# Another order of the linear-attention steps on all engines, in a two-layer transformer kernel

**Trace summary.** The page is one execution under the profiler, slowest core; times in us unless marked ns, Lnnn a source line. Parts: engine busy times, 40 slices in busy tenths (PEclk is TensorE's granted clock), DMA queues, the critical chain, the costliest instruction groups (busy, mean ns, idle before and its releaser), DMA issues.

```text
span 274.2 us, 5536 instructions; the slowest of 8 cores (271.2 to 274.2 us)
## 1 busy us (share of the span) xinstructions
PE 230.0 (84%) x2103; PEld 160.0 (58%) x2103; DVE 209.1 (76%) x490; ACT 140.5 (51%) x270; POOL 107.1 (39%) x108
## 2 busy tenths in 40 slices
PE   1779979989896887458959889999987999899993
PEld 0433343333343663136547587877876889788992
DVE  7777777899987799887588977778884776577554
ACT  2437756788875647535556524455432342542320
POOL 6704272000011102789989787777774000100000
PEclk9999988999999999968999979999999999999998
DMA  5889800000000000000000000000000000000000
GB/s 127 235 216 247 260 9 1 4 1 3 3 1 2 2 0 0 0 1 2 0 2 0 1 2 2 0 2 2 2 0 2 2 5 0 0 0 22 0 2 19
DMA packets 9961, 8.10 MB, mean 30 GB/s; under 512 B 3600, under 2 KB 8784, under 8 KB 9936
## 3 DMA queue, kind: packets, MB, share of 16 engines
q1 hardware_dynamic: 9504, 7.74, 10.7%
q10 hardware_dynamic: 432, 0.02, 0.1%
HBM read 7.46 MB, written 0.26 MB: 28 GB/s over the span
## 4 chain that ended last, share of the span: by engine, by line
PE 49%; DVE 21%; POOL 11%; ACT 7%; issue 6%; DMA 2%; SPq 1%; ACTq 0%; DVEq 0%
PE bank L1095 44%; POOL left L540 3%; DVE left L999 3%; POOL left L531 3%; POOL left L533 3%; DVE left L982 2%; ACT right L628 2%; DVE fmin L968 2%; PE bank L1340 2%; POOL left L544 2%; DVE xn L837 1%; DMA left<-in_L_attn_W_o_u 1%; DVE fsum L975 1%; PE bank L1264 1%; DVE NM L873 1%
## 5 line engine op out<-in xcount | busy, mean ns | idle before, releaser
L1095 PE MATMUL bank<-right 128*32 128x256 f32 (+3 forms) x496 | 53.2, 366 | 7.3 <-ACT right L628 1.9
L873 DVE TENSOR_REDUCE NM<-bank 128x1 f32<-128x512 f32 x64 | 40.7, 683 | 8.7 <-PE bank L1095 8.6
L1095 PEld LDWEIGHTS bank<-right 128*32 128x32 f32 (+2 forms) x496 | 20.1, 104 | 36.8 <-issue 9.6
L628 ACT ACTIVATE right<-bank 128x512 f32<-128x512 f32 x64 | 34.5, 593 | 9.7 <-PE bank L1095 9.5
L540 POOL TENSOR_TENSOR left<-left,frec 128x1024 f32<-128x1024 f32 x16 | 30.4, 1903 | 3.2 <-DVE frec L976 3.2
L1095 PE MATMUL bank<-right,w 128*128 128x256 f32 x128 | 30.6, 382 | 0.3 <-DVE right L1061 0.3
L678 ACT ACTIVATE left<-left 128x1024 f32<-128x1024 f32 x16 | 16.9, 1058 | 25.3 <-POOL left L533 25.3
L1095 PE MATMUL bank<-left,right 128*32 128x128 f32 x672 | 22.7, 284 | 4.9 <-DVE left L982 4.9
L1095 PEld LDWEIGHTS bank<-left,right 128*32 128x32 f32 x672 | 18.3, 113 | 12.9 <-DVE left L982 8.3
L719 ACT ACTIVATE right<-bank 128x256 f32<-128x256 f32 x32 | 12.2, 384 | 26.5 <-PE bank L1095 21.7
L1095 PEld LDWEIGHTS bank<-right,w 128*128 128x128 f32 x128 | 23.1, 191 | 3.2 <-DVE right L1061 0.7
(11 more groups left out here) (220 smaller groups left out, 422.0 us busy)
## 6 DMA issues: line engine op xcount, KB each, us to landing
w<-in_L_ffn_W SPq DMA_DIRECT2D x2, 1024.0 KB, 10.2
left<-in_L_attn_Wq SPq DMA_DIRECT2D x1, 512.0 KB, 5.7
left<-in_L_attn_Wk SPq DMA_DIRECT2D x1, 512.0 KB, 6.3
wv<-in_L_attn_Wv SPq DMA_DIRECT2D x1, 512.0 KB, 5.1
wo<-in_L_attn_Wo SPq DMA_DIRECT2D x8, 64.0 KB, 4.7
right<-NMT SPq DMA_DIRECT2D x32, 1.0 KB
left<-in_L_wmod SPq DMA_DIRECT2D x1, 384.0 KB, 6.5
xin<-in_L_attn_x SPq DMA_DIRECT2D x1, 256.0 KB, 3.4
```

Of the source, the lines that this page charges most:

```text
L628: nc.scalar.activation(PT[:, 2 * (q % 2):2 * (q % 2) + 2, x, :], bank[3 + p % 3][:, :].rearrange("p (c t) -> p c t", c=2), ACT.Exp, scale= ...
L873: nc.vector.tensor_reduce(NM[:, i, h:h + 1], bank[u % 3][:, :], AX.X, ALU.max, negate=True).then_inc(S["s1_red"], 1)
L1095: return nc.tensor.matmul(o, l, r, start=start, stop=stop)
```

**Timings so far.**

- time, median of 3: 275.4 us (274.77 to 276.73)
- profiled execution: 276.37 us, span of its slowest core 274.2 us
- spans of the 8 cores: 271.2 to 274.2 us
- PE (TensorE matmul) busy: 230.0 us, 84%
- DVE (VectorE) busy: 209.1 us, 76%
- ACT (ScalarE) busy: 140.5 us, 51%
- POOL (GpSimd) busy: 107.1 us, 39%

**Computes.**

```python
h = _layernorm(x) * (1 + cb) + sb
x = x + gb * _L0_ffn_ref(h, ...)      # silu(gate) * up, quantized, times w_down
h = _layernorm(x) * (1 + ca) + sa
# _L1_attn_ref, 16 heads of 64, features of 128:
f = jnp.einsum('hdf,bhld->bhlf', K, t)
feats = jnp.concatenate([softmax(f), softmax(-f)], -1); feats = jnp.maximum(feats, EPS)
kv = jnp.cumsum(kf[:, :, :, None, :] * v[..., None], axis=2)
o = jnp.einsum('bhlf,bhldf->bhld', qf, kv)
z = jnp.einsum('bhlf,bhlf->bhl', qf, jnp.cumsum(kf, axis=2)) + EPS
y = (o / z[..., None]) @ Wo
```

**Patch.** The order of items within a step becomes a table, STEP, of names and lags; the names that stood in fixed places of the loop are read from it. A step of the list had the order turn, features, f_shift, attend, project, f_exp, f_sum, divide, sum_kv, divided, scores, mask; it now has f_shift, turn, features, f_sum, divided, sum_kv, attend, divide, mask, scores, project, f_exp. As each engine has only its own part of an item, what changes is the order on each: ScalarE does divide ahead of f_exp, VectorE does f_sum and then divided ahead of sum_kv, TensorE does scores ahead of project. The item f_clamp, which no engine implements, is gone. LATER has other places: its first part opens a step, its third now comes between the turns and the features, and its second behind sum_kv.

```diff
@@ -135,16 +135,17 @@
 
 
 
-LATER = {0: ([], ["turn_h", "quant_h", "round_up"], ["quant_h", "down"]),
-         1: ([], ["quant_h"] * 2, ["down_add", "norm_a"] + ["quant_h"] * 2),
-         2: ([], ["scale_a", "turn_a", "ones1"], ["quant_h"] * 2 + ["turn_h"]),
-         3: ([], ["quant_h", "round_up"], ["quant_h", "down"]),
-         4: ([], ["quant_h"], ["quant_h"]),
-         5: ([], ["down_add", "norm_a"], []),
-         6: ([], ["scale_a"], ["turn_a"]),
-         7: ([], ["turn_h"], ["down"]),
-         8: ([], ["down_add", "norm_a"], []),
-         9: (["scale_a"], ["turn_a"], [])}
+LATER = {0: ([], ["norm_a"], ["turn_h", "down_add"]),
+         1: (["quant_h"], ["quant_h"], []),
+         2: (["scale_a", "quant_h"], [], ["down", "quant_h", "round_up", "quant_h"]),
+         3: (["ones1"], [], ["quant_h", "turn_a"]),
+         4: (["quant_h"] * 3, ["quant_h", "down", "round_up"], ["turn_h", "quant_h", "down_add"]),
+         5: (["quant_h", "norm_a"], [], []),
+         6: (["scale_a"], ["turn_a"], []),
+         7: ([], [], ["turn_h"]),
+         8: ([], ["down_add"], []),
+         9: (["norm_a", "scale_a"], ["down"], []),
+         10: (["turn_a"], [], [])}
 LATER_FIRST = dict(quant_h=2 * QUANT_STEPS + 4, turn_h=1, down=1, down_add=1, norm_a=1, scale_a=1, turn_a=1)
 
 
@@ -176,42 +177,33 @@
     return [] if n < FIRST_PROJECT else {FIRST_PROJECT: [0, 1, 2, 3], FIRST_PROJECT + 1: [4, 5]}.get(n, [k])
 
 
+STEP = [("f_shift", 0), ("turn_q", 4), ("turn_k", 4), ("later", 2), ("features", 0), ("f_sum", 1), ("divided", 5), ("sum_kv", 5), ("later", 1),
+        ("attend", 5), ("divide", 5), ("mask", 4), ("scores", 4), ("project_add", 0), ("project", 0), ("f_exp", 0)]
+
+
 def attention1_order():
 
 
     order, later = [("features", 0), ("f_raw", 0)], later_items()
-
-    def add(name, k, count=STEPS):
-        if 0 <= k < count:
-            order.append((name, k))
-
     for n in range(STEPS + LAG_ATTEND + 1):
-        k = n - LAG_ATTEND
-        at_first, after_features, at_last = later.get(n, ([], [], []))
-        order += at_first
-        add("turn_q", k)
-        add("turn_k", k)
-        if n + 1 < UNITS:
-            order += [("features", 3 * ((n + 1) // 2) + (n + 1) % 2), ("f_raw", n + 1)]
-            if n % 2 == 0:
-                order += [("features", 3 * (n // 2) + 2), ("value", n // 2)]
-        add("f_shift", n, UNITS)
-        add("f_clamp", n - 2, UNITS)
-        order += after_features
-        add("attend", k - 1)
-        for j in projects(n):
-            add("project", j)
-        add("f_exp", n, UNITS)
-        add("f_sum", n - 1, UNITS)
-        add("divide", k - 1)
-        add("sum_kv", k - 1)
-        add("divided", k - 1)
-        add("scores", k)
-        add("mask", k)
-        for j in projects(n):
-            if j % 4 == 3:
-                add("project_add", j // 4, NT)
-        order += at_last + EARLY_EXPERTS.get(n, [])
+        parts = later.get(n, ([], [], []))
+        order += parts[0]
+        for name, lag in STEP:
+            k = n - lag
+            if name == "features":
+                if n + 1 < UNITS:
+                    order += [("features", 3 * ((n + 1) // 2) + (n + 1) % 2), ("f_raw", n + 1)]
+                    if n % 2 == 0:
+                        order += [("features", 3 * (n // 2) + 2), ("value", n // 2)]
+            elif name == "later":
+                order += parts[lag]
+            elif name == "project":
+                order += [("project", j) for j in projects(n) if j < STEPS]
+            elif name == "project_add":
+                order += [("project_add", j // 4) for j in projects(n) if j % 4 == 3 and j < STEPS]
+            elif 0 <= k < STEPS:
+                order.append((name, k))
+        order += EARLY_EXPERTS.get(n, [])
     return order
```

**Outcome.** Change in run time: -1.4%.

| | before | after |
|---|---|---|
| time, median | 275.52 us (274.77 to 276.73) | 272.28 us (270.68 to 272.64) |
| profiled execution | 276.37 us, span 274.2 us | 270.68 us, span 268.5 us |

The ratio of after to before is 0.986, 95% interval 0.9817 to 0.9903: the kernel became 1.4% faster, 3.2 us by the medians. The two profiled executions lie 5.7 us apart, as the one of before is the longest of its runs and the one of after the shortest of its own; about 1 us of that stands ahead of the linear attention (the first minimum starts at 108.01 us before and at 107.03 us after). So the traces are used for where time goes, and the ratio for how much. One of the four executions of a later experiment, the kernel after with ScalarE's order put back, ran in a slower state of the chip (301.76 us) and is left out of its median.

A forecast was written before the change was run, and what follows sets the result against it. The prediction took a cycle through GpSimd, ScalarE and VectorE to bind early and TensorE from the ninth unit; 3 us of early steps plus 3 us of late TensorE idle made 6 us, so 269.4 us, range 264.5 to 273.8 us.

The forecast's parts named there:

- this cycle: Linear attention, early steps: shift, exponential, divisor's copy, reciprocal, mask and minimum stretch GpSimd's step from 5.1 to 6.1 us.
- a cycle over two steps: With the copy ahead of the exponential and divided outputs behind the feature sums, the cycle spans two steps, no longer binding.
- the divided outputs' place behind the feature sums on VectorE: Order on VectorE, named with ScalarE's copy ahead of the exponential as what makes the cycle span two steps.
- About 3 us won up to the ninth unit: Early linear attention: GpSimd keeps 5.1 us a step up to the ninth unit, winning about 3 us.
- the estimate of the new places' waits: Counted against the gain: VectorE's first-step wait for a down projection, under 1 us; scaling behind its norm, about 1 us once.
- such a wait in the first step only: VectorE waits in the first step for a down projection TensorE issues two steps on, under 1 us.
- TensorE binds from the tenth unit: After GpSimd's steps of 5.1 us up to the ninth unit, TensorE binds and keeps what is won.
- about 3 us of the late idle time go: Late steps, 184 to 212 us: of TensorE's 3.4 us of idle about 3 go.
- The sum: Whole kernel: 3 + 3 = 6 us won, all on the path, giving 269.4 us.
- the first term: GpSimd's steps up to the ninth unit stay at 5.1 us: about 3 us won.
- The second term: TensorE's idle in the late steps: about 3 of 3.4 us go.

**Why the prediction was right, and which of its steps missed.**

**The main cause is ScalarE's order.** In the kernel before, ScalarE did the divisor's copy only after the exponential, which waits for GpSimd's subtractions, while GpSimd's next subtractions waited, by way of VectorE's reciprocal, mask and minimum, for that copy. The cycle took 6.1 us a step; GpSimd's own work takes 5.11 us. With the copy ahead of the exponential and nothing else changed, the kernel took 273.97 us against 276.43 us, a ratio of 0.991, of the 0.986 of the whole change. With that order alone put back in the changed kernel it took 282.59 us, slower than before the change by 2.4%. The prediction named this cycle, and that a cycle over two steps does not bind; both hold.

**What else it gave to the cycle was misread.** It also named the divided outputs' place behind the feature sums on VectorE. They stood behind them before as well. What is new on VectorE is that they stand ahead of the sum of k and v. Together with ScalarE's order that gave a ratio of 0.987, too near 0.991 to be told from it; without ScalarE's order it is a loss, since the sum (0.42 us) then joins the cycle, 6.44 us a step instead of 6.1.

The spans of the cores show where the time went. From GpSimd's first subtraction of the first unit to that of the sixteenth, and from there to the end, in one profiled execution of each kernel, in us:

| kernel | first to sixteenth unit, 8 cores | from there to the end |
|---|---|---|
| before | 88.0 to 88.3 (7 cores), 89.6 (the profiled one) | 75.9 |
| before, with ScalarE's new order | 84.8 to 87.6 | 74.8 |
| before, with ScalarE's order and VectorE's swap | 83.9 to 88.5 | 74.6 |
| all new orders, old places | 85.1 to 88.2 | 74.7 |
| after | 85.4 (7 cores), 86.0 (the profiled one) | 74.7 |
| after, rounding and last layer norm moved | 86.4 (3 cores), 87.8 to 88.0 (5) | 74.7 |
| old orders, new places | 91.2 (6 cores), 92.5 and 92.6 (2) | 75.9 |
| after, with ScalarE's old order | 94.2 to 94.7 | 76.3 |

**"About 3 us won up to the ninth unit" was near in size, but the gain did not come there.** The steps into the seventh, eighth and ninth units do take 5.11 us. But against the first unit's, GpSimd's subtraction of the ninth starts 42.6 us on, where it had been 43.7: 1.1 us won. And the tenth's starts 50.9 us on, where it had been 50.5 (on the other seven cores 50.2 us, where it had been 50.4 to 50.7). What is ahead at the tenth unit is TensorE, by 46 matmuls, about one attend step of 1.5 us at full clock; with that and less idle time 2.6 us are won by the sixteenth unit on seven cores. The failed step is the estimate of the new places' waits, under 1 us and about 1 us. They are these, in VectorE's timeline after the change:

```profile
124.62 0.68 DVE L961 TENSOR_REDUCE fmax<-right 128x8 f32<-128x512 f32 x1
129.24 0.53 DVE L790 SCALAR_TENSOR_TENSOR bank<-right,bank 128x352 f32<-128x352 f32 x1 [3.94 <-ACT right L648]
...
152.86 0.42 DVE L985 COPY right<-bank 128x260 f32<-128x260 f32 x1
155.48 0.29 DVE L946 TENSOR_TENSOR xb<-xb,bank 128x128 f32<-128x128 f32 x1 [2.21 <-PE bank L1087]
155.69 0.68 DVE L974 TENSOR_TENSOR left<-bank,causal 128x512 f32<-128x512 f32 x1
```

In step 4 VectorE waits 3.94 us for ScalarE's rounding (L648), which its new place puts behind the copies of turned features and raw features, and these behind an exponential; the prediction did not have this wait at all. In step 8 the sum onto the residual (L946) stands ahead of the mask (L974) and waits 2.21 us for a down projection that TensorE issues in step 9. The prediction saw such a wait in the first step only.

**The new places are still not what the sum is short by.** With the core order of before and the new places alone the kernel took 279.72 us against 276.43 us, 3.3 us slower. But with the core order of after and the old places it took 273.09 us, a ratio of 0.986, the same as the whole change. The cores show two effects behind that zero. From 135 to 165 us TensorE's granted clock was 0.83 to 0.94 on all eight cores with the old places, and 1.00 on seven of eight (0.95 on one) with the new ones. With the old places the cores spread from 85.1 to 88.2 us; with the new ones seven lie together at 85.4 us. So the new places cost the cores that end first 0.2 to 0.3 us, and went together with a steadier clock on the cores that end last, which set the time. One execution of each was profiled, and no run shows that the places are the cause of the steadier clock.

**The lost time of GpSimd was not what the time hung on.** With other places for the rounding, the last residual sum and its layer norm, the wait in step 8 was gone (the one in step 4 only split), GpSimd kept 5.11 us from the sixth unit to the tenth, and the kernel took 273.31 us against 275.85 us, a ratio of 0.990: not faster than the change. The last tile's layer norm then came late, and TensorE idled 2.5 us for it on every core. On the three cores that kept a clock of 1.00 behind that idle time the way to the sixteenth unit was still 1 us longer than after the change (86.4 us against 85.4). On the other five the clock fell as well, to 0.57 of full speed over 4 us on the profiled one, that is nearly all at 1.2 GHz instead of 2.4, and the way was 87.8 to 88.0 us. The profiled core of the kernel before had paid the same there:

```profile
158.53 0.33 PE L1320 MATMUL bank<-ident,xn 128*128 128x128 f32 x1 [2.16 <-DVE xn L837]
158.78 2.59 PE L1095 MATMUL bank<-left,right 128*32 128x128 f32 x48
```

The 48 matmuls of an attend step take 2.59 us here and 1.52 us at full clock. In the changed kernel VectorE stands still in step 8, but the layer norm comes first thereafter, and TensorE idles only 0.98 us there and keeps a clock of 1.00. What the wait in step 8 cost GpSimd, the early layer norm gave back to TensorE. Whether the wait in step 4 costs anything by itself stays open. The Trainium skill, "TensorE: Matmul & The Clock Gate", section "What's actually happening", says that TensorE runs at 1.2 or 2.4 GHz by how busy it has been. The granted clocks here lie between half and full speed, as a mix of these two would; that three cores kept 1.00 behind the same 2.5 us shows that one idle time does not settle it.

**TensorE binds from the tenth unit: right. That about 3 us of the late idle time go: the larger miss.** From the tenth unit to the sixteenth TensorE is busy 35.68 of 35.9 us, and it was nearly full there before. Of the idle time after that, 3.06 us (20.70 less 17.64) before, 1.51 us (19.50 less 17.99) are left, and the way from the sixteenth unit to the end became 1.2 us shorter (75.9 us to 74.7). ScalarE's order alone brings nearly all of that (74.8 us).

**The sum** was 6 us, 269.4 us in all. Measured are 272.28 us and a ratio of 0.986, which on 275.5 us is 3.9 us. By the cores that lie together it is 2.6 us up to the sixteenth unit, where 3 were forecast, and 1.2 us behind it, where 3 were forecast. The direction and the cycle held, and the first term came near by a way that the prediction did not have. The second term is what makes the sum too large: half of the late idle time stayed.

**What to carry to other kernels.**

Where engines work through one fixed list, look for a short operation that stands behind a long one with which it has nothing in common, and follow whether what waits for it leads back to the long one in the same step: such a cycle sets the pace although no engine is full, and swapping two items on one engine can open it. An item's new place is to be judged with the order around it: here the same places cost 3.3 us with the old order and nothing with the new, and VectorE's and TensorE's new orders without ScalarE's made the slowest kernel of all. Before a wait of an engine is taken away, look at what its place makes early for the engine that is full. And where the slowest core sets the time, read all the cores: here the profiled core alone shows 3.6 us won up to the sixteenth unit, and seven others show 2.6 us.

**What the runs showed of the hardware.**

TensorE's clock fell on some cores after idle times that were not long. On the profiled core of the kernel before, an idle time of 2.16 us was followed by a granted clock of 0.58 over the next 3.5 us; on that of the kernel with the moved layer norm, 2.49 us by 0.57 over 4 us. Before the change, from the kernel's own busy time by stretch:

```profile
156.00:158.50 2.50, 0.37 (x1) 0.00 (x0) 2.47 (x5) 1.26 (x3) 2.31 (x2) 1.00 0.00 0
158.50:162.00 3.50, 3.47 (x52) 2.97 (x53) 2.54 (x4) 1.23 (x2) 2.85 (x3) 0.58 0.02 5
```

An idle time of 0.98 us in the kernel after left the clock at 1.00. But the idle time alone did not decide it. In the execution with the moved layer norm all eight cores idled 2.5 us at the same place in their work; on five the clock fell, and on three it stayed at 1.00. Core 3 is one of these:

```profile
161.12 0.33 PE L1312 MATMUL bank<-ident,xn 128*128 128x128 f32 x1 [2.48 <-DVE xn L829]
```

```profile
161.30:165.30 4.00, 4.00 (x60) 2.57 (x59) 2.54 (x5) 2.25 (x5) 3.57 (x3) 1.00 0.01 4
```

The fall itself cost 1.65 us, in both kernels: from the first to the sixteenth unit 89.64 us against 87.99 us before the change, and 88.0 us against 86.35 us with the moved layer norm, each time between the slowest core, whose clock fell behind that idle time, and the fastest, whose clock did not fall there. So a wait of TensorE cost its own length, and on the cores where the clock fell another 1.65 us.
